# A context product from packed operands in a fused decoder layer on one core

## What was changed

The weights `att` are written twice side by side (162 columns). Two transposes take 122 columns each (AH = 81 + 41), into two halves of one bank. The first stacks the 81 weights and the first 41 of them again, the second the last 41 and all 81 again. ScalarE copies both halves (256 columns) as fp32r; VectorE then goes over all 256 again and, by a sign for each row from `sign_s`, leaves the high part in rows 0 to 80 and puts the low part in rows 81 to 121. The context rows come in two orders from the host (`split`): `va` holds fp32r copies in the first order, `vb` holds the low part in rows 0 to 80 and the high part in the rest, in the second. Two matmuls over 121 and 122 rows then make the product. The second order of the rows is loaded into `yo` at the end of the first half. The boundary LATE, from which VectorE and not GpSimd makes the output, moves from NT - 3 to NT - 2, and the orders of operations in `b_step`, the seam and the drain change on all engines.

```diff
-        cv = sb("cv", [CW, B, D], F32)
+        cv = sb("cv", [AH, B, D], F32)
+        sign_s = sb("sign_s", [P, 2], F32)
-        cvh, cvl = R[0:CW, 2], R[0:CW, 3]
-        aTh, aTl = (R[0:CW, 4, n, 0:2 * P].rearrange("p (s n) -> p s n", s=2) for n in range(2))
+        va, vb = R[0:AH, 2], R[0:AH, 3]
+        cvx = yo[0:AH, 0:B, :]
+        aT = R[0:AH, 4, :, 0:2 * P].rearrange("p s (a n) -> p s a n", a=2)
-        att = wsum[:, 0, 0:2 * CW].rearrange("p (s n) -> p s n", s=2)
+        att = wsum[:, 0, 0:4 * CW].rearrange("p (s n) -> p s n", s=2)
...
+        attT = psAT[0:AH, :].rearrange("p (a b n) -> p a b n", a=2, b=2)[:, :, 0, :]
...
-        LATE = NT - 3
+        LATE = NT - 2
...
# sync, a_step
-                    load(cv[:, :, :], ctx_nat.rearrange("b n d -> n b d"), "cn")
+                    load(cv[:, :, :], ctx_nat[:, 0].rearrange("b n d -> n b d"), "cn")
+                    load(sign_s[:, :], row_sign, "sign")
+                if i == NT - 1:
+                    sp.wait_ge(s["xTl_set"], NT)
+                    load(cvx, ctx_nat[:, 1].rearrange("b n d -> n b d"), "cx")
...
# scalar, context_hi and attT_out
-                split_hi(cvh[:, n, :], cv[:, n, :], "cvh_set")
+                act.activation(va[:, n, :], cv[:, n, :], ACT.Copy)
+                act.wait_ge(w_in["cx"], 16)
+                split_hi(vb[:, n, :], cvx[:, n, :], "cvh_set")
...
-                split_hi(aTh[:, t % 2, :], psAT[0:CW, 0:P], "aTh_set")
+                split_hi(aT[:, t % 2], attT, "aTh_set")
...
# vector, context_lo, attention, attT_lo
-                split_lo(cvl[:, n, :], cv[:, n, :], cvh[:, n, :], "cvl_set")
+                dve.scalar_tensor_tensor(vb[:, n, :], f32(vb[:, n, :]), sign_s[0:AH, 1:2], cvx[:, n, :],
+                                         ALU.mult, ALU.add).then_inc(s["cvl_set"], 1)
...
-                dve.scalar_tensor_tensor(att[:, t % 2, :], expd, sm_[:, t % 4, 6:7], gau[:, t % 2, :],
+                dve.scalar_tensor_tensor(att[:, t % 2, :].rearrange("p (a n) -> p a n", a=2),
+                                         expd.unsqueeze(1).broadcast_to([P, 2, CW]), sm_[:, t % 4, 6:7],
+                                         gau[:, t % 2, :].unsqueeze(1).broadcast_to([P, 2, CW]),
                                          ALU.mult, ALU.mult).then_inc(s["a_set"], 1)
...
-                split_lo(aTl[:, t % 2, :], psAT[0:CW, 0:P], aTh[:, t % 2, :], "aTl_set")
+                dve.scalar_tensor_tensor(aT[:, t % 2], f32(aT[:, t % 2]), sign_s[0:AH, 0:1], attT, ALU.mult, ALU.add)\
+                    .then_inc(s["aTl_set"], 1)
...
# vector, order of b_step (only the moved ones)
-                if has(i, 2):
-                    attT_lo(i - 2)
-                if has(i, 0):
-                    mean_variance(2, i, "e_set")
...
-                if has(i, -1):
-                    qT_lo(i + 1)
+                if has(i, -2):
+                    qT_lo(i + 2)
                 if has(i, 2):
                     attT_lo(i - 2)
...
# tensor
-                pe.transpose(psAT[0:CW, 0:P], att[:, t % 2, :], id_s[:, :]).then_inc(s["P5_done"], 1)
+                pe.transpose(attT[:, 0, :], att[:, t % 2, 0:AH], id_s[:, :])
+                pe.transpose(attT[:, 1, :], att[:, t % 2, 2 * CW - AH:2 * CW], id_s[:, :]).then_inc(s["P5_done"], 1)
...
-                product(psW[:, :], lambda _: aTh[:, t % 2, :], lambda _: aTl[:, t % 2, :],
-                        lambda _: cvh[:, n, :], lambda _: cvl[:, n, :], 1).then_inc(s["P6_done"], 1)
+                pe.matmul(psW[:, :], aT[0:3 * CW - AH, t % 2, 0, :], va[0:3 * CW - AH, n, :], start=True, stop=False)
+                pe.matmul(psW[:, :], aT[:, t % 2, 1, :], vb[:, n, :], start=False, stop=True).then_inc(s["P6_done"], 1)
...
# tensor, order of b_step
+                if has(i, 6):
+                    last_product(i - 6)
+                if has(i, -2):
+                    qn_transposes(i + 2)
+                if has(i, 5):
+                    integer_transposes(i - 5)
                 if has(i, 0):
                     x1_transposes(i)
...
-                if has(i, -3):
-                    qn_transposes(i + 3)
-                if has(i, 5):
-                    last_product(i - 5)
-                if has(i, 4):
-                    integer_transposes(i - 4)
...
# host
+    half = len(ext) // 2
+    split = np.stack([np.concatenate([ext, ext[:len(ext) - half]]), np.concatenate([ext[half:], ext[:half], ext[half:]])])
+    is_low = np.arange(P) >= len(ext)
-        "ctx_nat": ctx[:, ext, :],
+        "ctx_nat": ctx[:, split, :],
+        "row_sign": np.stack([np.where(is_low, -1.0, 0.0), np.where(is_low, 0.0, -1.0)], axis=1).astype(np.float32),
```

More of the change, by code:

```diff
@@ L41, in decoder_kernel @@
     PH = wp_T.shape[2]
-    CW = ctx_nat.shape[1]
+    CW = positions.shape[2]
+    AH = ctx_nat.shape[2]
     CP = ctx_T.shape[3]
-    SQ = ctx_nat.shape[1] - 2 * WINDOW
+    SQ = CW - 2 * WINDOW
     T = S // P
@@ L153, in decoder_kernel @@
         expd = psAT[:, P:P + CW]
+        attT = psAT[0:AH, :].rearrange("p (a b n) -> p a b n", a=2, b=2)[:, :, 0, :]
         w_in = {n: sem(f"in_{n}") for n in
-                (*(f"{w}{c}" for w in ("wq", "wk") for c in range(DC)), "wv", "wo", "wa", "wp", "vp", "rhs", "rope", "pos", "mask", "id", "cT", "cn")}
+                (*(f"{w}{c}" for w in ("wq", "wk") for c in range(DC)), "wv", "wo", "wa", "wp", "vp", "rhs", "rope", "pos", "mask", "id", "cT", "cn", "cx", "sign")}
         xa_in = [sem("xa_in0"), sem("xa_in1")]
@@ L303, in b_step @@
             def b_step(i):
-                if has(i, 7):
-                    store(i - 7)
                 if has(i, -2):
                     load_b(i + 2)
+                if has(i, 6):
+                    store(i - 6)
             def drain():
-                for t in range(LAST - 7, NT):
-                    store(t)
+                store(NT - 8)
+                store(NT - 7)
+                store(NT - 6)
+                store(NT - 5)
+                store(NT - 4)
+                store(NT - 3)
+                store(NT - 2)
+                store(NT - 1)
             run(a_step, lambda: None, b_step, -2, drain)
@@ L475, in seam @@
                 head_products(0)
+                normalise_q(0)
                 head_products(1)
-                normalise_q(0)
+                normalise_q(1)
                 head_products(2)
-                normalise_q(1)
+                normalise_q(2)
                 head_products(3)
-                normalise_q(2)
+                head_products(4)
                 norm_scale(2, 0, 0, "e_set", 0)
                 normalise_q(3)
-                head_products(4)
                 head_products(5)
@@ L491, in drain @@
                 output(NT - 9)
+                column_scales(NT - 8)
                 norm_scale(3, NT - 5, 0, "y8_set", NT - 8)
                 norm_scale(2, NT - 2, 0, "e_set", NT - 5)
-                column_scales(NT - 8)
+                output(NT - 8)
+                column_scales(NT - 7)
                 norm_scale(3, NT - 4, 0, "y8_set", NT - 7)
-                output(NT - 8)
                 norm_scale(2, NT - 1, 0, "e_set", NT - 4)
-                column_scales(NT - 7)
+                output(NT - 7)
                 norm_scale(3, NT - 3, 0, "y8_set", NT - 6)
-                output(NT - 7)
                 column_scales(NT - 6)
+                output(NT - 6)
                 norm_scale(3, NT - 2, 0, "y8_set", NT - 5)
-                output(NT - 6)
                 column_scales(NT - 5)
+                output(NT - 5)
                 norm_scale(3, NT - 1, 0, "y8_set", NT - 4)
-                output(NT - 5)
                 column_scales(NT - 4)
                 output(NT - 4)
+                column_scales(NT - 3)
+                output(NT - 3)
             run(a_step, seam, b_step, 2, drain)
@@ L791, in b_step @@
                     score_scale(i - 1)
+                if has(i, 6):
+                    row_scale(i - 6)
                 if has(i, -2):
                     qT_hi(i + 2)
-                if has(i, 6):
-                    row_scale(i - 6)
                 if has(i, 1):
@@ L803, in b_step @@
                     x1T_out(i)
+                if has(i, 5):
+                    integers_out(i - 5)
             def seam():
+                k_hi(NT - 1)
                 m_hi(0, 0, psX)
-                k_hi(NT - 1)
                 q_out(NT - 2)
+                m_hi(0, 1, psT)
                 last_y_out(0)
                 last_y_out(1)
-                m_hi(0, 1, psT)
                 m_hi(0, 2, psK)
+                m_hi(0, 3, psQ)
+                qT_hi(0)
+                qT_hi(1)
                 context_hi(0)
+                context_hi(1)
@@ L814, in seam @@
+                ksum_out(1, psQ)
                 q_out(NT - 1)
[L815 to L818, removed]
                 m_hi(1, 0, psY[0])
+                m_hi(1, 1, psY[1])
+                m_hi(1, 2, psY[2])
                 qT_hi(2)
-                ksum_out(1, psQ)
```

(182 more changed lines are left out.)

30 lines of the change are left out of this document (11 added, 19 removed).

## The program it belongs to

```python
# stage 1: linear attention with rotary q and k (relu), 16 heads, then @ Wo
x = x + attention(layernorm(x))
# stage 2: windowed cross attention; c_t = layernorm(x), q = ctx
hid    = tanh(einsum('btc,pc->btp', c_t, W_p))
p_t    = Sq * sigmoid(einsum('btp,op->bto', hid, V_p))
window = clip(int(p_t) - 2 + arange(4), 0, Sq - 1)
qw     = take_along_axis(q, window)                       # four rows of ctx
scores = einsum('btwq,cq,btc->btw', qw, W_a, c_t)
a_t    = softmax(scores) * exp(-(window - p_t)**2 / 2)
x = x + einsum('btw,btwq->btq', a_t, qw)                  # the context product
# stage 3: int8 product, row scales for x and for rhs
x = x + dequantise(quantise(layernorm(x)) @ quantise(rhs))
```

## Where the time went without the edit

| what | before |
|---|---|
| time, median of 3 (range) | 532.85 us (532.85 to 533.52) |
| the profiled execution's own time, and its span | 533.32 us, 531.4 us |
| granted TensorE clock, mean | 1.00 of full speed |
| TensorE matmul busy | 523.5 us (99%) |
| VectorE busy | 459.0 us (86%) |
| GpSimd busy | 412.6 us (78%) |
| ScalarE busy | 295.7 us (56%) |
| chain of waits, share of TensorE | 94% |
| transfers | 41.91 MB, mean 79 GB/s |

### Its profile

The page is one execution under the profiler, slowest core; times in us unless marked ns, Lnnn a source line. Parts: engine busy times, 40 slices in busy tenths (PEclk is TensorE's granted clock), DMA queues, the critical chain, the costliest instruction groups (busy, mean ns, idle before and its releaser), DMA issues.

```text
span 531.4 us, 9491 instructions
## 1 busy us (share of the span) xinstructions
PE 523.5 (99%) x2622; PEld 423.3 (80%) x2637; DVE 459.0 (86%) x1098; ACT 295.7 (56%) x680; POOL 412.6 (78%) x519
## 2 busy tenths in 40 slices
PE   8999999999999999999999999999999999999996
PEld 7788888888878888888887788888888888888862
DVE  5898989898798769898896789999999999999886
ACT  6343343334454433333423356888888888888784
POOL 3788987877577769988875576799999999998575
PEclk9999999999999999999999999999999999999999
DMA  7236221218121111212100011122222222222113
GB/s 276 85 104 215 80 79 41 79 46 275 41 72 48 61 59 39 81 46 75 59 21 20 20 42 43 39 79 81 81 80 81 81 79 82 80 80 80 61 41 120
DMA packets 24208, 41.91 MB, mean 79 GB/s; under 512 B 4025, under 2 KB 4409, under 8 KB 24155
## 3 DMA queue, kind: packets, MB, share of 16 engines
q1 hardware_dynamic: 24155, 41.30, 24.3%
HBM read 32.90 MB, written 8.39 MB: 78 GB/s over the span
## 4 chain that ended last, share of the span: by engine, by line
PE 94%; ACT 1%; DVE 1%; issue 1%; DMA 1%; POOL 1%; SPq 0%; ACTq 0%; POOLq 0%; DVEq 0%
PE bank L1415 71%; PE bank L1627 7%; PE bank L1671 4%; PE bank L1595 3%; PE bank L1616 3%; PE bank L1567 1%; PE bank L1582 1%; PE bank L1657 1%; PE bank L1516 1%; DMA q_x<-in_wk 1%; PE bank L1636 1%; ACT wo_s L759 0%; PE bank L1435 0%; PE bank L1436 0%; PE bank L1556 0%
## 5 line engine op out<-in xcount | busy, mean ns | idle before, releaser
L1415 PE MATMUL bank<-wqh,R 128*128 128x512 f32 x384 | 131.4, 403 | 0.0
L1415 PE MATMUL bank<-wkh,R 128*128 128x512 f32 x384 | 130.2, 400 | 0.8 <-DVE wkl L897 0.8
L1415 PE MATMUL bank<-R 128*128 128x512 f32 (+1 forms) x480 | 120.6, 392 | 0.3 <-DVE R L897 0.3
L1415 PEld LDWEIGHTS bank<-R 128*128 128x128 f32 (+1 forms) x480 | 90.0, 188 | 21.6 <-DVE R L897 1.5
L1415 PEld LDWEIGHTS bank<-wkh,R 128*128 128x128 f32 x384 | 72.2, 188 | 18.0 <-DVE wkl L897 0.8
L1415 PEld LDWEIGHTS bank<-wqh,R 128*128 128x128 f32 x384 | 72.3, 188 | 17.1 <-DVE F L935 0.4
L516 ACT ACTIVATE R<-yo 128x512 fp32r<-128x512 f32 x32 | 20.2, 632 | 113.9 <-PE bank L1415 112.8
L349 POOL TENSOR_TENSOR R<-yo,R 128x512 fp32r<-128x512 f32 x32 | 41.5, 1298 | 51.5 <-ACT R L516 51.5
L1415 PE MATMUL bank<-wkl,R 128*128 128x512 f32 x192 | 75.9, 396 | 0.0
L1415 PE MATMUL bank<-wql,R 128*128 128x512 f32 x192 | 75.8, 395 | 0.0
L339 POOL TENSOR_TENSOR F<-F 128x256 f32<-128x256 f32 x64 | 57.7, 901 | 7.6 <-DVE F L935 5.8
(11 more groups left out here) (132 smaller groups left out, 1057.9 us busy)
## 6 DMA issues: line engine op xcount, KB each, us to landing
xin<-in_x SPq DMA_DIRECT2D x64, 256.0 KB, 2.7
yo<-in_x_T SPq DMA_DIRECT2D x32, 256.0 KB, 2.8
out<-yo SPq DMA_DIRECT2D x29, 256.0 KB, 2.0
q_x<-in_wk SPq DMA_DIRECT2D x4, 256.0 KB, 4.5
q_x<-in_wq SPq DMA_DIRECT2D x4, 256.0 KB, 5.6
q_x<-in_rhs_T SPq DMA_DIRECT2D x1, 1024.0 KB, 5.5
q_x<-in_wa_T SPq DMA_DIRECT2D x1, 1024.0 KB, 7.8
wv_s<-in_wv SPq DMA_DIRECT2D x1, 1024.0 KB, 5.7
```

What stands on the lines that cost most here:

```text
L1415: last = pe.matmul(ps, a(c), m(c), start=opens and c == 0 and k == 0, stop=closes and c == n - 1 and k == 2)
```

## Measured

About level: a run takes 0.27% more time than it did.

The changed kernel is slower: 535.01 us (median of 19 runs, 533.07 to 535.87) against 533.33 us for the kernel before (19 runs beside them, 532.67 to 534.54). The medians are 1.7 us apart. The ratio, taken over all runs, is 1.0027 (95% interval 1.0018 to 1.0036), that is 1.4 us lost, where a gain of 3.4 us was expected.

What follows compares the result with a forecast made beforehand. The prediction took TensorE to set the pace in the second half, with VectorE just under it at 6.5 against 6.70 us a tile. From 532.85 us it took 28 x 0.12 = 3.4 us, giving 529.4 us, range 528.0 to 531.8.

Steps and rivals of the forecast that it cites:

- the cost of the transfers: Seam between the halves: TensorE stays the bound with unchanged work, the extra load and copies hide behind it; no cost counted.
- The term of the gain: Second half: a tile loses a 0.233 us matmul, gains a 0.11 us transpose; 28 tiles x 0.12 = 3.4 us saved.
- The drain: End of the kernel: VectorE hands one tile's output to ScalarE and GpSimd, two more filler matmuls are issued; taken as even.
- longer attention operations: VectorE, second half: attention multiply 81 to 162 columns, low half of transpose 128 to 256; 0.21 us more a tile.
- The way to the other side: Second half: VectorE keeps its wait, reaches 7.0 us a tile, outgrows TensorE; 28 tiles cost 4.5 us, 537.3 us; slower: 0.06.
- the new order: VectorE, second half: the queries' 512-column low half precedes the wait for ScalarE's copy; most of 0.49 us a tile goes.

## Afterwards

### Why the prediction was wrong

**The main cause** is a load in the first half of the kernel, far from the product that was changed. The context rows are loaded in a burst at 119 us. The change makes that load 122 partitions high instead of 81, and it then runs on 2 of the 16 transfer engines: in the kernel before with this one load made 122 high, the transfers took 12.6% of 16 engines in the stretch behind it, the next issue was held 7.35 us, and the time rose from 533.4 to 537.3 us. With the changed kernel's loads padded to 128 partitions (more bytes, 512 KB and not 488), the issue behind the rows took 0.47 us and not 8.14, and the time was 530.2 us against 535.0. What is lost is TensorE's time, idle for 3.03 us between 140 and 150 us. It waits there, through other engines, for two x tiles: the transposed one was issued at 130.6 us and not near 122, and the other landed 9.3 us after its issue and not 3.5.

**The step that failed** is the cost of the transfers. The prediction said that at the seam between the halves "the extra load and the extra copies there hide behind" TensorE. That looks at the new second load, issued late. The first load, whose tile goes from `[CW, B, D]` to `[AH, B, D]`, has no term in the sum: its cost was put at nothing without a reason, and so was any loss in the first half. The runs put it at 3.9 us in the kernel before and 4.8 us in the changed one. It is the number of engines that costs, not the bytes, since the padded load has more of them. Why x tiles of 128 partitions are late behind it is argued only: part of each would go to the two engines that still have earlier rows to move. That fits the trace of the changed kernel, in which the transfers ran at 12.2% of 16 engines from 137 to 141 us, when the two x tiles landed (139.9 and 140.5 us). The second load is as high, is issued at 276 us and does the same: the transfers fell to 12.6% of 16 engines (279 to 280 us), the issue right behind it was held 3.26 us, and that x tile landed 12.5 us after its issue. But TensorE was busy all of 260 to 320 us, so it cost nothing that the trace shows.

**The term of the gain was right where TensorE sets the pace.** The prediction took one 512-column matmul out of a tile and put one transpose in: a tile falls from 6.82 to 6.70 us. It fell to 6.68, since a matmul of 512 columns gave 0.23 us back and a transpose took 0.11, and the twelve matmuls of the attention product beside them fell a little as well (2.82 to 2.79). 28 tiles x 0.12 us was to give 3.4 us. By the chains of waits of the two profiled executions, from the attention transpose of tile 3 to that of tile 28 (332.67 to 502.78 us before, 336.36 to 503.13 after) the changed kernel gains 170.11 - 166.77 = 3.34 us in 25 tiles. With the loads padded the whole gain is 533.4 - 530.2 = 3.2 us (2.5 to 4.7 by the interval of the ratio). That this is so near 3.4 is in part luck: by the traces a tile gave a little more than said and the drain took 0.85 us back, so the second half as a whole gains 2.6 us.

**The sum of the two traces** closes with it. Up to the first attention transpose of the second half the changed kernel is 319.05 - 315.25 = 3.80 us behind; it gains 0.11 us in the filling of the pipeline and 3.34 us in the steady tiles; from tile 28's transpose to the end it takes 29.47 us against 28.62, 0.85 us more: 3.80 - 0.11 - 3.34 + 0.85 = 1.20 us, the difference of the spans. Of the 3.80 us, 0.55 are already there when the burst begins (the x tile ahead of it is issued at 118.82 and not 118.27 us). That comes from the start of the kernel, where a weight chunk landed later, with loads that the change leaves alone; the same mark stood between 117.64 and 118.82 us in the six profiled kernels, so it is taken as spread. Of the rest, 3.03 us are recorded idle and 0.2 are not accounted for.

**The clock.** The profiled execution of the changed kernel, 534.47 us, is one of its faster ones. It ran at a mean granted clock of 1.000; 12 of the 19 executions ran at 0.996 or 0.997, with a median of 535.10 us, and the other seven have a median of 533.82. In the kernel with only the signs' load moved away, TensorE was idle from 144 to 146.4 us and the clock was 0.50 of full speed, the 1.2 GHz level, from 148 to 150 us, and 0.86 over the ten from 140 to 150: about 1.4 us of full speed lost, at a mean of 0.996 for the whole. Two of the five executions of the kernel before with the taller load were at 0.996. None of the four executions with the loads padded was below 0.998, and one of the 19 of the kernel before timed with them. So in most executions the idle seems to have cost a dip of the clock as well, about 1.3 us on top of 3.0. Where the clock fell in the executions without a trace is not known.

**The drain** was taken as even, and it is 0.85 us longer; it is 0.85 us longer in the padded kernel too, and 0.76 us longer with the product alone and the old drain. The last tiles have little TensorE work to hide behind and VectorE is on the chain there with its longer attention operations. They cost 0.25 us more in a tile (287 to 471 ns and 303 to 369 ns), where the prediction had 0.21. That these make the 0.85 us was not tested.

**The way to the other side** that was named, VectorE growing to 7.0 us a tile with its 0.49 us wait kept, did not come, and it would not have come with the old orders either: with the packed product alone the wait fell from 0.49 to 0.13 us a tile and a tile took 6.68 us. TensorE sets a tile's length, so VectorE's wait for ScalarE's copy was slack: with more work in front of it VectorE came to the copy later. Adding the whole wait to the longer work counted the same time twice. With the new order the wait went to 0.0 us, as said, but the new order was not needed for it. The sum of that rival also has a slip: 7.0 us is 0.18 and not 0.16 over 6.82, so 28 tiles would have cost 5.0 and not 4.5 us.

The measured 535.0 us lies above the range of 528.0 to 531.8 us. Its upper end is still 1.05 us under the kernel before, and leaves no room for 3 us or more lost in the first half.

### What to carry to other kernels

When a tile's number of partitions changes, read the load that fills it as well as the engine that uses it: pad it to 128 partitions, as here, even if that moves more bytes (other heights were not run), and look at what is issued behind it in the same queue. Where TensorE is busy throughout, a tile that comes later than its lead costs time, also one that has nothing to do with the part that was changed. Read the lead from the trace: in the kernel before an x tile landed at 131.2 us and was first used at 138.0, and in the changed kernel the tile that landed 12.5 us after its issue, near 289 us, cost nothing. Don't add an engine's wait for a faster neighbour to its own longer work; the wait gives way first.

### What the runs showed of the hardware

- In a stretch with only large packets, while a load of 122 partitions x 2 rows of 2 KB was under way, the transfers moved 49 GB/s at 12.6% of 16 engines (127 to 128 us of the kernel before with that load alone made 122 high). The changed kernel shows the same behind its second load of this height: 49 GB/s, 12.6% (279 to 280 us). In the changed kernel with the loads padded to 128 partitions they moved 401 GB/s from 127 to 128 us and 359 GB/s from 128 to 129 us.
- The issue of a transfer can itself be held: 7.35, 7.83 and 8.14 us in the three kernels with the first load 122 high, against 0.4 to 0.6 us in the others, whichever transfer came next (signs or positions). That the queue of the two busy engines was full is the likely reason, and is argued only.
- The 1 KB of signs, issued at 121.15 us in the changed kernel, landed 17.8 us later, 8.14 of them in the issue itself; what is behind a load on few engines waits with it, however small.
- The same idle of TensorE can cost a dip of the clock or none. Idle for 2.33 us up to 146.4 us, in the kernel with the signs' load moved away, it was followed by a granted clock of 0.50 from 148 to 150 us; idle for 2.31 us up to 147.3 us in the changed kernel, and for 2.29 us up to 146.1 us in the kernel before with the taller load, it was followed by a clock of 1.00.
